# Attention loop of a macaron block: from one head pair at a time to steps of two head pairs

**Profiler page.** How to read it: one execution, slowest core, us unless ns; L and a number is a source line. 1 busy time by engine, 2 the same in 40 slices (tenths; PEclk the granted TensorE clock), 3 DMA queues, 4 the chain that set the end, 5 groups by cost and what they waited for, 6 DMA issues and landing times.

```text
span 820.0 us, 18238 instructions
## 1 busy us (share of the span) xinstructions
PE 760.7 (93%) x5674; PEld 572.6 (70%) x5674; DVE 582.7 (71%) x1700; ACT 590.3 (72%) x1854; POOL 471.6 (58%) x397
## 2 busy tenths in 40 slices
PE   5864979999999999999999999999999999998794
PEld 3833946777777777777777777777777777776384
DVE  6751528568787787878787877877888787857362
ACT  3651318879788888887888888797978888886231
POOL 4773524655656566656565757565666566565243
PEclk8575999999999999999999999999999999999897
DMA  8951510000000000000000000000000000000130
GB/s 237 327 179 57 174 50 6 3 7 2 28 2 26 2 26 0 26 1 23 0 23 8 12 6 10 7 11 8 10 9 7 9 1 9 2 9 1 53 91 26
DMA packets 38051, 30.48 MB, mean 37 GB/s; under 512 B 4539, under 2 KB 34958, under 8 KB 37985
## 3 DMA queue, kind: packets, MB, share of 16 engines
q1 hardware_dynamic: 32448, 23.14, 9.8%
q0 software_dynamic: 4096, 5.94, 2.2%
q10 hardware_dynamic: 1440, 0.69, 0.3%
HBM read 15.41 MB, written 18.97 MB: 42 GB/s over the span
## 4 chain that ended last, share of the span: by engine, by line
PE 54%; issue 16%; POOL 16%; DVE 7%; DMA 3%; ACT 2%; ACTq 1%; POOLq 0%; DVEq 0%; SPq 0%
PE SC L1101 10%; PE Z L1123 9%; PE PT L1021 7%; POOL shared L639 7%; PE PJ L1005 4%; POOL zl L625 4%; POOL disp L353 3%; PE Z L1035 3%; PE PJ L1043 2%; PE PJ L1006 2%; PE PJ L1007 2%; PE PJ L1044 2%; PE PJ L1045 2%; ACT shared L721 1%; PE PJ L414 1%
## 5 line engine op out<-in xcount | busy, mean ns | idle before, releaser
L639 POOL TENSOR_TENSOR shared<-shared,rsum 128x1024 f32<-128x1024 f32 x128 | 243.0, 1898 | 232.3 <-DVE rsum L877 190.9
L721 ACT ACTIVATE shared<-SC,nbias 128x256 f32<-128x256 f32 x512 | 236.9, 473 | 0.0
L868 DVE TENSOR_REDUCE nbias<-SC 128x2 f32<-128x512 f32 x256 | 164.4, 683 | 88.9 <-PE SC L1101 88.9
L1021 PE MATMUL PT<-ident,shared 128*128 128x128 f32 x1024 | 148.0, 274 | 2.6 <-POOL shared L639 2.6
L1101 PE MATMUL SC<-QK 64*128 64x256 f32 x1024 | 145.2, 402 | 0.8 <-ACT shared L721 0.8
L1123 PE MATMUL Z<-X 128*64 128x256 f32 x1024 | 138.8, 392 | 0.2 <-ACT zf L736 0.2
L1021 PEld LDWEIGHTS PT<-ident,shared 128*128 128x128 f32 x1024 | 117.3, 142 | 3.7 <-POOL shared L639 3.7
L721 ACT ACTIVATION_READ_ACCUMULATOR shared<-SC,nbias 128x1 f32 x512 | 105.7, 206 | 0.0
L716 ACT ACTIVATE QK<-PJ 128x512 f32<-128x512 f32 x128 | 76.5, 598 | 39.7 <-PE PJ L1007 39.7
L1101 PEld LDWEIGHTS SC<-QK 64*128 64x128 f32 x1024 | 88.2, 186 | 23.3 <-issue 1.3
L625 POOL TENSOR_TENSOR zl<-zf,zh 128x256 fp32r<-128x256 f32 x128 | 93.5, 731 | 6.8 <-ACT zf L736 6.7
(11 more groups left out here) (175 smaller groups left out, 1557.7 us busy)
## 6 DMA issues: line engine op xcount, KB each, us to landing
disp<-empty SPq DMA_DIRECT2D x8, 516.0 KB, 6.8
wqk<-disp SPq DMA_DIRECT2D x12, 258.0 KB, 2.9
X<-in_x_dram SPq DMA_DIRECT2D x4, 512.0 KB, 6.9
ewo<-in_wo_dram SPq DMA_DIRECT2D x8, 256.0 KB, 8.3
x_dram<-shared SPq DMA_DIRECT2D x4, 512.0 KB, 7.4
X<-in_wi_dram SPq DMA_DIRECT2D x8, 256.0 KB, 5.6
shared<-x_dram SPq DMA_DIRECT2D x16, 128.0 KB, 2.1
out_dram<-r_row SPq DMA_DIRECT2D x16, 128.0 KB, 1.8
```

Of the source, the lines that this page charges most:

```text
L639: nc.gpsimd.tensor_tensor(v, v, bc(rsum[q][:], SEQ), ALU.mult).then_inc(prob_ready, 1)
L721: ins = nc.scalar.activation(prob[p % 4][:, h, c, :], SC[p % 2][h][:, c * SEQ:(c + 1) * SEQ], ACT.Exp, bias=nbias[p % 4][:, k:k + 1], accu ...
L868: nc.vector.tensor_reduce(nbias[p % 4][:, 2 * h:2 * h + 2], SC[p % 2][h][:].rearrange("p (c k) -> p c k", c=2), AX.X, ALU.max, negate=True ...
L1021: ins = nc.tensor.transpose(PT[h][:, j * SEQ + c * P:j * SEQ + (c + 1) * P], prob[tp % 4][:, h, c, j * P:(j + 1) * P], ident[:])
```

**Old kernel.**

| | before |
|---|---|
| time, median of 3 | 822.39 us |
| the profiled execution, its time and its span | 822.5 us, 820.0 us |
| TensorE busy | 760.7 us (93%) |
| VectorE busy | 582.7 us (71%) |
| ScalarE busy | 590.3 us (72%) |
| GpSimd busy | 471.6 us (58%) |
| first and last score matmul start | 121.5 and 744.2 us |
| transposes of the next batch's input (L996), two batches in a row | 300.55 and 340.37 us |
| one score matmul, its mean (8 records a pair) | 402 ns |
| VectorE: one maximum of a bank; one copy of a PSUM bank | 683 ns; 680 ns |
| ScalarE: one exponential of 256 columns, its accumulator read; one copy of a bank | 473 ns, 206 ns; 598 to 605 ns |
| VectorE: routing pick of one batch, first start to last (316.19 to 318.75) | 2.56 us |
| VectorE: input statistics of one batch (321.04 to the next maximum at 323.61) | 2.57 us |
| VectorE: routing statistics of one batch (302.86 to the next maximum at 305.12) | 2.26 us |

**Computes.**

```python
x = x + 0.5 * _L0_ffn_ref(_layernorm(x, axis=-1), ...)   # routed to 8 experts
x = x + _L0_attn_ref(_layernorm(x, axis=-1), ...)        # the part of the change
x = x + 0.5 * _L0_ffn_ref(_layernorm(x, axis=-1), ...)   # routed to 8 experts

def _L0_attn_ref(x, w_q, w_k, w_v, w_o):                 # x: 16 x 256 x 128, 16 heads of 64
    q = jnp.einsum('bsd,hdk->bhsk', x, w_q)
    k = jnp.einsum('bsd,hdk->bhsk', x, w_k)
    v = jnp.einsum('bsd,hdk->bhsk', x, w_v)
    scores = jnp.einsum('bhqk,bhmk->bhqm', q, k) * scale
    weights = jax.nn.softmax(scores, axis=-1)
    z = jnp.einsum('bhqm,bhmk->bhqk', weights, v)
    z = jnp.transpose(z, (0, 2, 1, 3)).reshape(b, s, h * dk)
    z = jnp.einsum('bse,ed->bsd', z, w_o)
    return x + z
```

**Change tried.** A step is now two head pairs. TensorE computes the scores of both pairs one after the other (all four SC banks), then Z of both pairs of two steps before (one full bank Z), then only work of the whole array: Q and K of the next step's first pair, the transposes of the first pair of the step before, and, after it has waited for the exponentials of the step's first pair, the small jobs (now in bank SC[0][1]), V for both tiles (bank SC[0][0]), Q and K of the second pair, and the transposes of the second pair. The next step's first scores wait until V and the small jobs have been read. ScalarE takes the exponentials in the same step as the scores; V is copied once a step (128x512), and Z is copied as 128x512; VectorE copies Q and K of every second pair. The small jobs of VectorE, which lay in eight turns, lie in four steps. The diff, cut to its core:

```diff
...
+NS = NPAIR // 2
...
+        VPS = SC[0][0]
+        MB = SC[0][1]
+        HALF = MB[:, 0:SEQ]
...
+            def normalise(b, p):
...
+                for s in range(NS):
+                    zb, zs = steps_back(b, s, 3)
                     if valid(zb):
...
+                        z_low(zb, zs)
+                    if s == 0 and valid(b - 2):
+                        route_rstd(pool, 1, b - 2)
+                    if s == 3 and valid(b - 2):
                         pool.wait_ge(R[1]["x_done"], b - 1)
                         pool.wait_ge(R[1]["dest_ready"], b - 1)
...
+                    if valid(b):
+                        normalise(b, 2 * s)
+                    if s == 3 and valid(b - 2):
+                        route_scatter(pool, 1, 0)
+                    if valid(b):
+                        normalise(b, 2 * s + 1)
+                    if s == 0 and valid(b + 1):
                         prep_rstd(b + 1)
...
+            def exps(b, p, h):
+                g = at(b, p)
+                act.wait_ge(bias_ready, 2 * g + h + 1)
+                if not (isinstance(b, int) and g < 4):
+                    act.wait_ge(pT_ps, 2 * g - 6)
...
+            def z_high(b, s):
+                act.wait_ge(z_ps, step_of(b, s) + 1)
+                if s == 0 and not is_first(b):
+                    act.wait_ge(o_ps, b)
+                if not (isinstance(b, int) and step_of(b, s) < 2):
+                    act.wait_ge(z_lo, step_of(b, s) - 1)
+                nc.scalar.activation(zh[:, 2 * s:2 * s + 2, :].rearrange("p a q -> p (a q)"), Z[:], ACT.Copy)
+                nc.scalar.activation(zf[s % 2][:], Z[:], ACT.Copy).then_inc(z_ready, 1)
...
+                for s in range(NS):
+                    nb, ns = next_step(b, s)
+                    tb, ts = steps_back(b, s, 1)
+                    zb, zs = steps_back(b, s, 2)
+                    if s == 2 and valid(b - 2):
+                        route_exp(1, b - 2)
+                    if valid(b):
+                        exps(b, 2 * s, 0)
+                        exps(b, 2 * s, 1)
+                        exps(b, 2 * s + 1, 0)
                     if valid(nb):
...
+                        qk_part(nb, 2 * ns)
+                    if valid(tb):
+                        probT_even(tb, 2 * ts)
+                    if s == 0 and valid(b - 2):
+                        route_tT(1, b - 2, [HALF], SEQ)
+                    if s == 1 and valid(b + 1):
+                        prep_hi(b + 1, 1 - par)
                     if valid(b):
...
+                        exps(b, 2 * s + 1, 1)
+                        act.wait_ge(v_ps, step_of(b, s) + 1)
+                        nc.scalar.activation(V[:, :, s * SEQ:(s + 1) * SEQ],
+                                             VPS[:].rearrange("p (t c) -> p t c", t=BT), ACT.Copy).then_inc(v_ready, 1)
+                    if s == 2 and valid(b - 1):
                         act.wait_ge(o_ps, b)
                         nc.scalar.activation(oT.rearrange("p t d -> p (t d)"), o_bank(b), ACT.Copy) \
                             .then_inc(oT_ready, 1)
...
                     if valid(tb):
...
+                        probT_even(tb, 2 * ts + 1)
+                    if valid(zb):
+                        z_high(zb, zs)
+                    if s == 0 and valid(b - 2):
+                        residual(1, b - 2, x2)
...
+            def qk_part(b, p):
+                dve.wait_ge(qk_ps, at(b, p) + 1)
+                if not (isinstance(b, int) and at(b, p) < 2):
+                    dve.wait_ge(scores_ps, 2 * at(b, p) - 2)
+                nc.vector.tensor_copy(QK[p % 2][:], PJ[:]).then_inc(qk_ready, 1)
...
+                for s in range(NS):
+                    nb, ns = next_step(b, s)
+                    tb, ts = steps_back(b, s, 1)
                     if valid(b):
...
+                        maxima(b, 2 * s)
+                        maxima(b, 2 * s + 1)
+                    if s == 0 and valid(b - 2):
+                        route_norm(dve, 1, b - 2, x2, tokid[:, seq(b - 2)])
+                    if s == 1 and valid(b + 1):
+                        prep_norm(b + 1, 1 - par)
+                    if s == 3 and valid(b - 2):
                         route_final(dve, 1, b - 2)
...
+                    if valid(b):
+                        inverse_sums(b, 2 * s)
+                    if valid(tb):
+                        probT_odd(tb, 2 * ts)
+                    if s == 1 and valid(b + 1):
                         prep_lo(b + 1, 1 - par)
...
+                    if s == 1 and valid(b - 2):
+                        read_logits(dve, 1, b - 2, LOGITS)
+                    if valid(nb):
+                        qk_part(nb, 2 * ns + 1)
+                    if s == 2 and valid(b - 2):
+                        if valid(b - 1):
+                            dve.wait_ge(oT_ready, b)
+                        read_ranks(dve, 1, b - 2, RANKS)
+                    if s == 3 and valid(b - 1):
+                        add_attention(b - 1, 1 - par)
+                    if valid(b):
+                        inverse_sums(b, 2 * s + 1)
                     if valid(tb):
...
+                        probT_odd(tb, 2 * ts + 1)
+                    if s == 0 and valid(b + 1):
+                        prep_stats(b + 1, 1 - par)
+                    if s == 1 and valid(b - 2):
                         route_pick(dve, 1, b - 2)
...
+                    if s == 3 and valid(b - 1):
                         dve.wait_ge(o_added, b)
                         route_stats(dve, 1, b - 1, x2)
...
+                    if s == 3 and valid(b + 1):
+                        prep_x1y(b + 1, 1 - par)
...
+            def pe_qk(b, p, par):
                 if p == 0:
                     pe.wait_ge(yT_lo, b + 1)
+                if not (isinstance(b, int) and at(b, p) == 0):
+                    pe.wait_ge(qk_ready, at(b, p))
...
+            def pe_v(b, s, par):
+                part = slice(s * SEQ, (s + 1) * SEQ)
+                for j in range(BT):
+                    t = slice(j * P, (j + 1) * P)
+                    o = VPS[:, j * SEQ:(j + 1) * SEQ]
+                    nc.tensor.matmul(o, yTh[par][:, t], wvh[:, part], start=True, stop=False)
+                    nc.tensor.matmul(o, yTh[par][:, t], wvl[:, part], start=False, stop=False)
+                    ins = nc.tensor.matmul(o, yTl[par][:, t], wvh[:, part], start=False, stop=True)
+                ins.then_inc(v_ps, 1)
...
+            def middle(b, s, par):
+                if s == 0 and valid(b - 2):
+                    pe.wait_ge(R[1]["tok_done"], b - 1)
                     for j in range(BT):
...
+                        ins = nc.tensor.transpose(MB[:, j * P:(j + 1) * P], rt[1]("row", 0)[:, j, 0:D], ident[:])
                     ins.then_inc(R[1]["tT_ps"], 1)
...
+                    left.append(("tT", -2))
+                if s == 1 and valid(b - 2):
+                    pe.wait_ge(R[1]["tT_ready"], b - 1)
                     for j in range(BT):
...
+                        ins = nc.tensor.matmul(LOGITS[:, j, :], rt[1]("tokT", 0)[:, j, :], gateT[:],
                                                start=True, stop=True)
                     ins.then_inc(R[1]["logit_ps"], 1)
...
+                    left.append(("logit", -2))
+                if s == 1 and valid(b + 1):
+                    pe_yT(b + 1)
+                    left.append(("yT", 1))
+                if s == 2 and valid(b - 2):
+                    pe.wait_ge(R[1]["hot_ready"], b - 1)
+                    pe_ranks(1, 0, RANKS).then_inc(R[1]["rank_ps"], 1)
+                    left.append(("rank", -2))
+                if s == 2 and valid(b) and valid(b - 1):
+                    pe.wait_ge(z_lo, step_of(b - 1, NS))
+                    pe_o(b, range(NPAIR)).then_inc(o_ps, 1)
+                    left.append(("o", -1))
+                if s == 3 and valid(b - 1):
+                    pe.wait_ge(oT_ready, b)
+                    for c in range(BT):
+                        ins = nc.tensor.transpose(MB[:, c * P:(c + 1) * P], oT[:, c, :], ident[:])
+                    ins.then_inc(o_back_ps, 1)
+                    left.append(("o_back", -1))
...
+                for s in range(NS):
+                    nb, ns = next_step(b, s)
+                    tb, ts = steps_back(b, s, 1)
+                    zb, zs = steps_back(b, s, 2)
+                    g = at(b, 2 * s)
+                    if valid(b):
+                        for i in range(2):
+                            pe.wait_ge(qk_ready, g + i + 1)
+                            if not is_step0(b, s):
+                                pe.wait_ge(exp_done, 2 * (g + i) - 2)
+                            if i == 0 and not is_step0(b, s):
+                                pe.wait_ge(v_ready, step_of(b, s))
+                            if i == 0:
+                                wait_mb_free(b)
+                            pe_scores(b, 2 * s + i)
+                    if valid(zb):
+                        pe_z(zb, zs)
```

(135 more changed lines are left out.)

185 lines of the change are left out of this document (29 added, 156 removed).

**Outcome.** The changed kernel took 871.83 us (median of 4, 869.12 to 874.77) against 822.85 us beside it: ratio 1.06, 95% interval 1.0559 to 1.064. The forecast was 858 us, 805 to 890.

A forecast was written before the change was run, and what follows sets the result against it. TensorE was to lose the bound to VectorE's rounds with end-of-step jobs and the exponentials behind their maxima. 42.7 us a batch against 38.9 gave plus 60, two thirds taken as plus 36: 858 us, range 805 to 890.

The forecast's parts named there:

- The main cause: Attention loop: exponentials follow their maxima in the same step, slack of a whole pair gone; 42.7 us a batch against 38.9.
- The gain of fewer switches: TensorE switching between whole array and halves: 1.6 us a step of two pairs before, 0.65 after, saving 0.95 a step.
- The sum of a batch: Four steps: three of about 10.9 to 11.2 us, the fourth, with output projection, 9.6; together 42.7 us against 38.9.
- VectorE's round of 6.8 us: VectorE's own work in each step, claimed as 6.8 us plus the small jobs at the step's end.
- the pick (2.56): Small VectorE job at the end of a step, claimed to add 2.56 us there.
- a discount to two thirds: Of the plus 60 us, for small jobs fitting in holes counted as closed and some stretched by GpSimd now; plus 36.
- the ring of a step: Scores to next scores too long by itself: 868 to 876 us with two jobs moved; no chance given.
- the small transpose that stands before V in TensorE's list: Step 0 routing-row transposes cause the loss: moved behind V, about 48 us less, 815 to 835; no chance given.

**Why the prediction was right, and where its terms were off.**

The forecast was slower, 858 us with 805 to 890, and the kernel took 871.8 us against 822.9 beside it.

**The main cause, as forecast.** In the changed loop the exponentials follow their maxima within one step, and the maxima stand in VectorE's list behind the small jobs that close the step before. Little is in hand any more: what those jobs take beyond VectorE's last copy moves the exponentials, and most of it TensorE too (of the 2.0 us of input statistics 0.6 reached TensorE). In the profile ScalarE waited 66.7 us of 280 for the maxima, where it had not waited, VectorE waited 4.0 us for the scores, where it had waited 34.3, and TensorE idled 36.2 us of 305, where it had idled 1.1. With three of those jobs left out (input statistics, routing statistics, and the x1y pair, two 128x128 operations that scale and shift a batch's input) the changed kernel took 815.6 us, 56 less. With all work kept and only the input statistics and the x1y pair moved from the end of a step into its middle it took 853.7.

**What made the jobs long.** Much of their time is VectorE held by GpSimd: an addition of 128x2 elements at the end of step 3 took 3.50 us on average, until GpSimd's run of work ended. With GpSimd's multiplication of the probabilities cut from 128x1024 to 128x32 (the rest stays unnormalised) it took 1.15, and the changed kernel 801.6 us, 70 less. The same cut gave the kernel before only 9 us (812.8), though its VectorE is held as much: its routing scale took 1.49 us, its 128x2 mean of the input 0.95, four 128x128 operations 1.0 to 1.1 each. TensorE idled there only 1.1 us of 305. So the holding is old and its exposure is new, and with the cut in both the changed kernel is the faster, 801.6 against 812.8. The size was also shown with all work kept: GpSimd's 1.28 us subtraction moved behind its next multiplication in one step of four gave 844.1 us, 28 less.

The Trainium skill, "SBUF — State Buffer", section "Who interferes with whom", says that a VectorE instruction with two inputs in SBUF contends with a GpSimd instruction that reads SBUF, and that the later one waits for the whole of the other. The trace agrees: the 3.52 us addition ended with GpSimd's work at 323.95, while the maxima, with their one input in PSUM, took 683 to 686 ns in every one of these kernels. Held were also operations with one tensor in SBUF: the 128x128 ones with two scalars a row took 1.13 and 0.99 us in the kernel before and 0.34 with the multiplication cut.

**The gain of fewer switches: 0.95 us a step forecast, about 0.9 measured.** A step without projection took TensorE 8.15 us of work, about 0.2 of it for two small transposes (the distance that they took in the kernel before, 340.37 to 340.58), against 2 x 4.41 for two pairs: about 0.9. Sixteen score matmuls in one group took 1.93 us to the next group, where eight had taken 1.07. The Trainium skill, "TensorEngine Tiling (Array Packing)", section "Tiling Modes", says that a change of the tiling mode drains TensorE; the trace agrees, with these numbers. The gain was there, and it was eaten.

**The clock, for which the forecast had no term.** After TensorE's wait of 3.4 us in step 0 the granted clock was 0.50, the lower level of 1.2 GHz, for the next 3 us, and V with the second Q and K took 2.69 us (328.89 to 331.58) instead of 1.40 (308.25 to 309.65). In the changed kernel this came in each of the 14 batches that have this wait inside the loop; in the kernel before the clock did not fall in the loop. With the subtraction moved it fell in 4 of 14, and there a batch with a fall took 1.0 us more than one without. So by an estimate at that price some 14 of the 40 us that the loop lost are the clock's, and somewhat more, since three of the falls were longer and their batches took 43.8 to 44.0 us instead of 42.7. The clock follows from the waits and is no cause of its own. Why it fell in some batches and not in others after waits of 2.2 to 2.4 us, these runs do not show.

**The sum of a batch came near, in part by luck.** The forecast added four steps to 42.7 us a batch; in the middle of the loop a batch took 43.1. But its stated terms do not give that sum. VectorE's round of 6.8 us with the input statistics (2.57), the pick (2.56) or the routing statistics and the x1y pair (4.1) behind it makes 9.4, 9.4 and 10.9 us, with 9.6 for the step of the output projection 39.3 in all; about 11 us were set down for each of the three, so 3.4 us a batch stand there that no term names. The forecast then set the 42.7 against 38.9, the average of the whole loop before with its lighter first batches, where a batch in the middle had taken 39.8. This made the excess 60 us, too large; a discount to two thirds, given as a guess that jobs would fit into holes, should have brought it to 40 and was written as 36. The loop lost 40. The clock was not in the sum at all, so that the agreement is one of errors that cancel.

Counted from maxima to maxima, step 2 took 9.65 us (302.40 to 312.05) for 9.6 forecast, step 0 10.0 (325.31 to 335.27) and step 1 9.9 (335.27 to 345.17) for about 11 each, but step 3 13.3 (312.05 to 325.31) for about 11. Two terms were mis-sized. VectorE's round was 7.9 us in steps 3 and 0 (312.05 to 319.94, 325.31 to 333.26), not 6.8. And of the small jobs the x1y pair took 0.60 us instead of the 1.90 of before, the routing statistics 4.9 instead of 2.3, because GpSimd's work now fell on the latter. The duration of a held instruction belongs to its place in time and does not move with it.

**The drain of the pipeline, also left out.** From the last score group to the bridge of dummy matmuls before the second FFN the changed kernel took 39.6 us (782.63 to 822.25), the kernel before 25.8 (743.63 to 769.40). Of the 52.7 us between the spans of the two profiled executions (872.7 and 820.0) 40.1 are the loop's, 13.8 the drain's, and the loop began 1.2 us earlier. The clock has a part here too: from 800.00 to 809.44 TensorE worked at half clock in the changed kernel, some 4.7 us by estimate, where the kernel before had the full clock until 766. The diff puts the transposes of a batch's routing rows into step 0 of the batch after next, where they stood in the last pair of the next, so more of the routing is left when the last scores are done; that this is the reason was not tried.

**Other causes that fell.** That the ring of a step (scores, maxima, exponentials, V, next scores) is too long whatever VectorE does besides was not the cause: moving two jobs, with the same ring, changed the time by 18 us, and without three jobs the same ring took 815.6. Nor was the small transpose that stands before V in TensorE's list, though the profile books 3.42 us of idle time before it: moved behind V it left 868.8 us, and the wait was then for the exponentials.

What stays open: how the 56 us of the left-out jobs split between their own instructions, the holding in them and the clock, which did not fall in that loop. The effects overlap, and no kernel took them away one by one.

**What to carry to other kernels.**

When a loop is regrouped for one engine, follow one result around (scores, maxima, exponentials, V, next scores) and ask which engine's other jobs stand inside that circle; a job that cost nothing with a turn in hand can cost up to its full length without it. Put such jobs behind the first instruction that someone waits for, and place VectorE's jobs whose inputs lie in SBUF where GpSimd is idle. A wait of TensorE can cost more than its length: look at the granted clock behind it. A wait booked on one releaser says who was last, not what to remove: look at what else would have held the engine at that moment.

**What the runs showed of the hardware that was not expected.**

- VectorE's addition at 320.45 was not let in between GpSimd's instructions: it stayed through the end of a scatter's issue (319.82 to 320.79), the multiplication (320.81 to 322.72) and the subtraction (322.66 to 323.95) that followed without a gap. With the subtraction moved away it ended after the multiplication, at 313.50.
- TensorE's granted clock fell to 0.50 for 3 us after a wait of 3.42 us and stayed 1.00 after one of 2.18 us, but in the same kernel as the latter it fell after one of 2.28 us; a fall cost a batch 1.0 us.
- With the multiplication cut in the changed kernel the pick's two operations were held no longer (1.23 and 1.20 us became 0.17 and 0.18), but the one that now met other work of GpSimd rose from 0.17 to 1.09 us.
